# One phase for layer 1's weights, their folding and the sum pass's tables, with transfers on two queues

**Trace summary.** How to read it: one execution, slowest core, us unless ns; L and a number is a source line. 1 busy time by engine, 2 the same in 40 slices (tenths; PEclk the granted TensorE clock), 3 DMA queues, 4 the chain that set the end, 5 groups by cost and what they waited for, 6 DMA issues and landing times. The chain is left out here.

```text
span 6246.2 us, 121838 instructions
## 1 busy us (share of the span) xinstructions
PE 5227.9 (84%) x23976; PEld 4142.6 (66%) x23977; DVE 3719.3 (60%) x11434; ACT 2592.2 (42%) x6633; POOL 2909.2 (47%) x2298
## 2 busy tenths in 40 slices
PE   1879998899988999889987895977777774999797
PEld 1668887788876888778875674844444443777446
DVE  4846665566655666544437343467777777676573
ACT  2535555455553555534431341122222224995121
POOL 1414444244433444245554000057777772988552
PEclk8989999999999999999999997988888886999898
DMA  7636665366644566356655001269999994994001
GB/s 206 129 81 119 120 121 101 84 121 119 119 92 91 120 120 120 72 114 125 128 99 164 10 0 25 71 215 314 316 318 316 314 317 134 280 271 139 7 1 46
DMA packets 693650, 883.54 MB, mean 141 GB/s; under 512 B 90855, under 2 KB 592631, under 8 KB 692078
## 3 DMA queue, kind: packets, MB, share of 16 engines
q1 hardware_dynamic: 502574, 533.68, 28.1%
q0 software_dynamic: 189600, 334.91, 27.4%
q10 hardware_dynamic: 1312, 13.16, 0.5%
HBM read 590.79 MB, written 290.68 MB: 141 GB/s over the span
## 5 line engine op out<-in xcount | busy, mean ns | idle before, releaser
L1705 POOL DMA_INDIRECT edge_sums<-both_e_comb,both_e_sidx x600 | 956.3, 1594 | 1315.8 <-ACT both_e_comb L1753 758.8
L2282 POOL DMA_INDIRECT scores_rows<-kv_d,scores_idx x832 | 805.5, 968 | 532.9 <-ACT scores_idx L1250 293.2
L2336 PE MATMUL scores_qe_ps<-Q,scores_hotT 125*128 x1664 | 690.6, 505 | 271.2 <-DVE scores_prod L2349 251.5
L2336 PEld LDWEIGHTS scores_qe_ps<-Q,scores_hotT 125*128 125x128 f32 x1664 | 308.6, 231 | 477.1 <-issue 463.5
L785 PE MATMUL both_hid_ps<-both_hbT,m_W 128*128 128x250 f32 x2400 | 613.5, 378 | 6.6 <-ACT both_hbT L683 6.6
L807 PE MATMUL both_ff_ps<-m_W,both_gelu 128*125 128x256 f32 x2400 | 616.4, 379 | 0.4
L1705 POOL DMA_INDIRECT edge_sums<-last_e_comb,last_e_sidx x200 | 318.7, 1594 | 360.4 <-ACT last_e_comb L1753 188.8
L2349 DVE TENSOR_TENSOR scores_prod<-scores_rows,scores_qe_ps 128x256 f32<-128x256 f32 x832 | 349.4, 420 | 192.5 <-DMA scores_rows<-kv_d,scores_idx 159.8
L807 PEld LDWEIGHTS both_ff_ps<-m_W,both_gelu 128*125 128x125 f32 x2400 | 425.6, 187 | 53.4 <-ACT both_gelu L707 1.6
L2306 ACT COPY scores_hotT<-scores_turned_ps 125x128 f32<-125x128 f32 x832 | 220.5, 265 | 574.9 <-PE scores_qe_ps L2336 555.7
L1283 POOL TENSOR_TENSOR sum_wr<-sum_rows,MK_SC 128x528 f32<-128x528 f32 x330 | 390.4, 1212 | 147.0 <-DMA sum_rows<-v_tiles_d 118.0
(11 more groups left out here) (650 smaller groups left out, 11184.1 us busy)
## 6 DMA issues: line engine op xcount, KB each, us to landing
sum_rows<-v_tiles_d SPq DMA_DIRECT2D x440, 264.0 KB, 3.5
v_tiles_d<-scores_rows SPq DMA_DIRECT2D x832, 132.0 KB
both_e_rows<-xn_d SPq DMA_DIRECT2D x600, 128.0 KB, 4.5
both_e_srow<-src_steps SPq DMA_DIRECT2D x75, 512.0 KB, 6.3
last_e_rows<-xn_d SPq DMA_DIRECT2D x200, 128.0 KB, 4.7
both_qin<-q_d SPq DMA_DIRECT2D x75, 250.0 KB
q_d<-both_q SPq DMA_DIRECT2D x75, 250.0 KB
scores_rows<-kv_d,scores_idx POOLq DMA_INDIRECT x832
```

The lines of the kernel that those rows point to most:

```text
L1705: pool.indirect_dma_start(self.acc[u % REPLICAS], bass.IndirectOffsetOnAxis(ap=self.sidx[:, b, u:u + 1], axis=0), self.comb[:, b % self.de ...
L2282: pool.indirect_dma_start(rows[:, u, :], None, kv_d, bass.IndirectOffsetOnAxis(ap=idx[:, u // 4, u % 4:u % 4 + 1], axis=0)).then_inc(ring[ ...
L2336: pe.matmul(qe[:, u % 4, 0:D], hotT[:, u % 2, :], tile_of(Q, n[u % 4]), start=True, stop=True).then_inc(s["q_ps"], 1)
```

**Starting point.**

| what | value |
|---|---|
| time, median of 3 (lowest, highest) | 6260.31 us (6257.9, 6260.82) |
| the profiled execution's own time | 6247.93 us |
| its span in the profile | 6246.2 us |
| granted TensorE clock, mean of the span | 0.927 |
| TensorE matmul busy | 5227.9 us (84%) |
| VectorE busy | 3719.3 us (60%) |

**Task.**

```python
k = (h @ Wk.T + bk).reshape(n, H, DK)
q = (h @ Wq.T + bq).reshape(n, H, DK)
v = (h @ Wv.T + bv).reshape(n, H, DK)
k = jnp.einsum('nhd,hde->nhe', k, rel_att)
v = jnp.einsum('nhd,hde->nhe', v, rel_msg)
score = jnp.einsum('ehd,ehd->eh', q[dst], k[src]) * rel_pri / sqrt_dk
m = jax.ops.segment_max(score, dst, num_segments=n)
ex = jnp.exp(score - m[dst])
z = jax.ops.segment_sum(ex, dst, num_segments=n)
agg = jax.ops.segment_sum(v[src] * (ex / z[dst])[:, :, None], dst, num_segments=n)
trans = agg.reshape(n, D_OUT) @ Wa.T + ba
alpha = jax.nn.sigmoid(skip)
return trans * alpha + h * (1.0 - alpha)
```

**Patch.**

`sum_tables` is gone, and `Layer1.prepare` makes everything in one phase. SyncE issues the steps' tables, the attention blocks, the four weights and biases and the stores; ScalarE issues the gains, alpha, the message blocks and the mixer's two weights, then takes the exponential and copies the folded weights out of PSUM, which has two banks each for weights and biases in place of one. VectorE interleaves the tables' arithmetic with the folding's. Large temporaries of the tables lie in `buf` (`MK_SC`), passed as `spare`, which is first written in the projection. The phase has 26 semaphores; the three had 22 together.

```diff
--- before
+++ after
-def sum_tables(nc, G, T):
...
-    def prepare(self, nc, G, ctx, T):
+    def prepare(self, nc, G, ctx, T, spare):
...
-        with ExitStack() as tmp:
...
-            fold(nc, G, "l1_fold", [
...
+        A, ident = G["A"], G["ident"]
+        heads, folds = D // HEAD, 4
+        c_d, b_d = G["dram"]("sum_pack_d", [SUM_BLOCKS, 128], I32), G["dram"]("sum_tile_d", [SUM_BLOCKS, 128], I32)
+        place_d, rel_d = G["dram"]("places", [1, STEP_COLS], I32), G["dram"]("sum_targets", [EP, PACK, SUM_BLOCKS * 128])
+        G["sum_packs"], G["sum_tiles"], G["sum_targets"], G["places"] = c_d, b_d, rel_d, place_d
+        packs = G["dst_tiles"].rearrange("(c k) e -> c (k e)", k=PACK)
+        sems = dict(iota=0, steps=0, link=0, made=0, rel=0, targets=0, stored=0, placed=0, read=0,
+                    clear=0, att=0, msg=0, pri=0, rest=0, exp=0, alpha=0, scales=0, turned=0, spread=0, ps=0, out=0, row=0,
+                    **{f"load{n}": 0 for n in range(folds)})
+        with phase(nc, "l1prep", sems) as (block, s, sb, ps):
+            att, msg, scale, gain = (sb(n, [128, HALVES, 128]) for n in ("att", "msg", "scale", "gain"))
+            pri, alpha = sb("pri", [128, HALVES]), sb("alpha", [128, 1])
+            W = [sb(f"W{n}", [128, HALVES, D]) for n in range(folds)]
+            bc = [sb(f"b{n}", [128, HALVES]) for n in range(folds)]
+            bb = [sb(f"bb{n}", [128, HALVES, TP]) for n in range(folds)]
+            jobs = [(A["L1_gnn_Wq"], A["L1_gnn_bq"], scale, self.WqT[:], self.bq[:]),
+                    (A["L1_gnn_Wk"], A["L1_gnn_bk"], att, self.WkT[:], self.bk[:]),
+                    (A["L1_gnn_Wv"], A["L1_gnn_bv"], msg, self.WvT[:], self.bv[:]),
+                    (A["L1_gnn_Wa"], A["L1_gnn_ba"], gain, self.WaT[:], self.ba[:])]
+            wide = ETILES // PACK
+            ends, gotf, rel = spare[:, 0:ETILES], spare[:, 1024:2048], spare[:, 2048:3072]
+            less, every, last, cf = (spare[:, 3072 + 512 * k:3072 + 512 * k + wide] for k in range(4))
+            gotf, rel = (t.rearrange("p (k e) -> p k e", k=k) for t, k in ((gotf, SUM_BLOCKS), (rel, PACK)))
+            ci, si = sb("ci", [128, wide], I32), sb("si", [128, SUM_BLOCKS], I32)
+            sf, c, b, first = (sb(n, [128, SUM_BLOCKS]) for n in ("sf", "c", "b", "first"))
+            c_i, b_i, k_i = (sb(n, [128, SUM_BLOCKS], I32) for n in ("c_i", "b_i", "k_i"))
+            got = sb("got", [128, SUM_BLOCKS, PACK * EP], I32)
+            ef, nf, more = (sb(n, [1, STEP_COLS]) for n in ("ef", "nf", "more"))
+            place = sb("place", [1, STEP_COLS], I32)
+            tq, tp, psW, psb = ps("tq"), ps("tp", PACK), ps("W", 2), ps("b", 2)
+            def blocks_of(table, k):
+                c, r = divmod(k, 128 // HEAD)
+                rows = slice(r * HEAD, (r + 1) * HEAD)
+                return table[rows, c, rows], rows, c
+            @block.gpsimd
+            def _(pool):
+                pool.iota(ci[:], [[1, wide]], base=1, channel_multiplier=0).then_inc(s["iota"], 1)
+                pool.iota(si[:], [[128, SUM_BLOCKS]], base=0, channel_multiplier=1).then_inc(s["iota"], 1)
+                pool.wait_ge(s["made"], 1)
+                for k in range(SUM_BLOCKS):
+                    pool.indirect_dma_start(got[:, k, :], None, packs, bass.IndirectOffsetOnAxis(ap=k_i[:, k:k + 1], axis=0)
+                                            ).then_inc(T["packs_gathered"], 16)
+                pool.wait_ge(T["packs_gathered"], 16 * SUM_BLOCKS)
+            @block.sync
+            def _(sp):
+                sp.dma_start(ends, G["last_steps"].to_broadcast([128, ETILES])).then_inc(s["steps"], 16)
+                for dst, src in ((T["n"], G["step_nodes"]), (T["e"], G["step_edges"])):
+                    sp.dma_start(dst[:], src.rearrange("(a k) p -> a (k p)", a=1)).then_inc(s["steps"], 16)
+                sp.wait_ge(s["clear"], 1)
+                for k in range(heads):
+                    sp.dma_start(blocks_of(att, k)[0], A["L1_gnn_rel_att"][k]).then_inc(s["att"], 16)
+                for n, (Wd, bd, _, _, _) in enumerate(jobs):
+                    sp.dma_start(W[n][:], Wd.rearrange("(c p) i -> p c i", p=128)).then_inc(s[f"load{n}"], 16)
+                    sp.dma_start(bc[n][:], bd.rearrange("(c p) -> p c", p=128),
+                                 allow_slow_non_contiguous=True).then_inc(s[f"load{n}"], 16)
+                sp.wait_ge(s["made"], 1)
+                for table, made in ((c_d, c_i), (b_d, b_i)):
+                    sp.dma_start(table.rearrange("k p -> p k"), made[:], allow_slow_non_contiguous=True).then_inc(s["stored"], 16)
+                sp.wait_ge(s["placed"], 1)
+                sp.dma_start(place_d, place[:]).then_inc(s["stored"], 16)
+                sp.wait_ge(s["read"], PACK)
+                sp.dma_start(rel_d, rel).then_inc(s["stored"], 16)
+                sp.wait_ge(s["stored"], 64)
+            @block.scalar
+            def _(act):
+                for k in range(heads):
+                    _, rows, c = blocks_of(att, k)
+                    act.dma_start(pri[rows, c:c + 1], A["L1_gnn_rel_pri"][k:k + 1].rearrange("(a d) -> a d", a=1)
+                                  .to_broadcast([HEAD, 1]), allow_slow_non_contiguous=True).then_inc(s["pri"], 16)
+                act.dma_start(alpha[:], A["L1_gnn_skip"].rearrange("(a d) -> a d", a=1).to_broadcast([128, 1]),
+                              allow_slow_non_contiguous=True).then_inc(s["pri"], 16)
+                act.wait_ge(s["clear"], 2)
+                for k in range(heads):
+                    act.dma_start(blocks_of(msg, k)[0], A["L1_gnn_rel_msg"][k]).then_inc(s["msg"], 16)
+                act.dma_start(self.Wm[:], A["L1_mix_W_qkv"].rearrange("(c p) n -> p c n", p=128)).then_inc(s["rest"], 16)
+                act.dma_start(self.Wmo[:, 0, :], A["L1_mix_W_out"]).then_inc(s["rest"], 16)
+                act.wait_ge(s["pri"], 16 * (heads + 1))
+                act.activation(alpha[:], alpha[:], ACT.Exp, scale=-1.0).then_inc(s["exp"], 1)
+                for n, (_, _, _, out, _) in enumerate(jobs):
+                    act.wait_ge(s["ps"], n + 1)
+                    act.copy(out, psW[:, n % 2, :].rearrange("p (m o) -> p m o", m=HALVES)).then_inc(s["out"], 1)
+                act.wait_ge(s["rest"], 32)
+            @block.vector
+            def _(v):
+                count = [0]
+                def link(ins):
+                    count[0] += 1
+                    ins.then_inc(s["link"], 1)
+                    v.wait_ge(s["link"], count[0])
+                v.memset(att[:], 0.0).then_inc(s["clear"], 1)
+                v.memset(msg[:], 0.0).then_inc(s["clear"], 1)
+                v.memset(every, 1.0)
+                v.wait_ge(s["iota"], 2)
+                v.tensor_copy(sf[:], si[:])
+                link(v.tensor_copy(cf, ci[:]))
+                v.tensor_scalar(T["src"][:], T["src"][:], float(NODES - 1), None, ALU.min)
+                v.wait_ge(s["steps"], 48)
+                link(v.tensor_tensor(last, ends.rearrange("p (c k) -> p c k", k=PACK)[:, :, PACK - 1], cf, ALU.subtract))
+                for k in range(SUM_BLOCKS):
+                    link(v.scalar_tensor_tensor(out=less, in0=last, scalar=sf[:, k:k + 1], in1=every,
+                                                op0=ALU.is_lt, op1=ALU.mult, accum_out=c[:, k:k + 1]))
+                link(v.tensor_scalar(c[:], c[:], float(PACKS - 1), None, ALU.min))
+                link(v.tensor_tensor(b[:], sf[:], c[:], ALU.subtract))
+                link(v.tensor_scalar(b[:], b[:], float(NT - 1), None, ALU.min))
+                v.tensor_scalar(first[:], b[:], float(TP), None, ALU.mult)
+                v.tensor_scalar(c_i[:], c[:], float(PACK), None, ALU.mult)
+                v.tensor_copy(b_i[:], b[:])
+                link(v.tensor_copy(k_i[:], c[:]))
+                v.sem_inc(s["made"], 1)
+                v.wait_ge(s["exp"], 1)
+                link(v.tensor_scalar(alpha[:], alpha[:], 1.0, None, ALU.add))
+                link(v.reciprocal(alpha[:], alpha[:]))
+                v.tensor_scalar(self.keep_h[:], alpha[:], -1.0, 1.0, ALU.mult, ALU.add)
+                for k in range(HALVES):
+                    v.tensor_scalar(gain[:, k, :], ident[:], alpha[:], None, ALU.mult)
+                    d = v.tensor_scalar(scale[:, k, :], ident[:], pri[:, k:k + 1], HEAD ** -0.5, ALU.mult, ALU.mult)
+                d.then_inc(s["scales"], 1)
+                for n in range(folds):
+                    v.wait_ge(s[f"load{n}"], 32)
+                    for k in range(HALVES):
+                        d = v.tensor_scalar(bb[n][:, k, :], G["ones"][:, 0:TP], bc[n][:, k:k + 1], None, ALU.mult)
+                    d.then_inc(s["spread"], 1)
+                v.tensor_copy(ef[:], T["e"][:])
+                link(v.tensor_copy(nf[:], T["n"][:]))
+                v.memset(more[:], 0.0)
+                link(v.tensor_scalar(nf[:], nf[:], float(ETILES), None, ALU.add))
```

(83 more changed lines are left out.)

**After the run.** Change in run time: -0.63%.

The changed kernel takes 6219.66 us, the median of 4 runs (6213.41 to 6225.01), against 6259.1 us for the kernel before; the ratio is 0.9937 with a 95% interval of 0.9922 to 0.9953, which is 29 to 49 us less. The prediction was 6224 us.

What follows compares the result with a forecast made beforehand. No engine was taken as the limit, but three serial chains of issue, landing and short steps. Their 69.5 us less 33.6 us for the merged phase saves 36 us, giving 6224 us, range 6214 to 6236 us.

Steps and rivals of the forecast that it cites:

- the saving comes off the end one for one: Three serial phases before the projection: the program is serial around them, so what their 69.5 us lose shortens the whole time.
- The granted clock behind the change: Later stages, TensorE busy for 5227.9 us: a granted clock 1% lower would add up to 52 us, ending at 6276 us.
- the merged phase takes 33.6 us from its first transfer: Merged phase: VectorE's work and waits end at 30 us, then the store and the phase's end take 3.6 us.
- The exponential: ScalarE, merged phase: ready 13 to 14 us after the start, about 6 us after VectorE has the pack indices.
- The end of the phase: End of the merged phase: the store and the phase's end take 3.6 us before the projection.
- VectorE's end: VectorE, merged phase: done at 30 us, from 20 of work, 2 and 6 of waits, and 2 of small waits.
- VectorE's own work: VectorE, merged phase: 22.5 us of work less four copies of about 0.7 us moved to ScalarE, some 20 us.
- the first loads: VectorE, start of the merged phase: waits of about 2 us for the first loads.
- the small waits between the steps: VectorE, merged phase: 2 us more for small waits between dependent steps.
- a colder TensorE: Projection's start: with four semaphores more it may take 1 or 2 us back; fewer barriers give as much.
- the gathers end 20.4 us after the phase's start: Tables' chain: gathers end at 20.4 us, targets stored 4.5 later, next work 3.6 after; 28.5 us as the minimum.
- the 36 us that had been put: Whole change: the three phases' 69.5 us less 33.6 us for the merged phase saves 36 us.

Runs made afterwards that it cites:

- the execution in which the bias took 3.6: Changed kernel with VectorE's work on the fourth bias moved behind the first two bias rows; one run of 6215.28 us, stretch 34.1 us.

**Why the prediction was right, and where its steps were off.**

**The main cause.** The change saves time mainly because three chains that each spent most of their time waiting now wait at the same time; of 32.5 us this gives about 22. From the last statistics instruction ahead of them to the projection behind them the kernel took 70.7 us before and 38.2 us after. VectorE, the busiest engine there, had 22.5 us of work in 70 us before and has 19.9 us in 37 us after. With the tables put back into a phase of their own that stretch took 54.4 us (ratio of times to before 0.9958), so laying the tables beside the rest gives 16.2 us. The other 16.4 us are overlap only in part. In the traces of that kernel and of the one before, 5.8 us come from loading the weights while the gains and alpha are made ready, 6.4 us from an exponential that waits for fewer transfers, issued on two queues, and 6 us from the folding's own chain (14.6 us before, 8.6 us then), which got a second PSUM bank and copies on ScalarE; a tables' phase longer by 1.3 us and the phase's end take off some. The sum in the prediction had the move of the copies, but not the second bank. No run leaves out the bank or the copies alone, so what they are worth once the tables lie beside them is open.

**It is not the second queue.** With all transfers on SyncE's queue the merged phase kept the whole gain: 6213.15 against 6251.29 us, ratio 0.9939 against 0.9937 for the changed kernel, and 35.0 us for the stretch. The three old phases with 17 transfers moved to ScalarE's queue gained 5.7 us in the stretch, ratio of times 0.9991 (0.9981 to 1.0). This agrees with the Trainium skill, DMA: Bandwidth & Descriptors, section "Issuing engines are not separate DMA queues": transfers of different engines run on the same 16 DMA engines, and issuing on several saves issue time alone.

**Nor the phases' ends.** Three phases without work in front of the merged one cost 1.05 us each. In the kernel before, 3.6, 0.9 and 1.6 us lie between the last work or store of a phase and the first work behind it, 6.1 us in all, and the one end that is left takes 4.1 us (4.4 from the issue of the last store). So the ends give 2 of the 32.5 us.

**Predicted: the saving comes off the end one for one.** Right within what can be measured. The stretch fell by 32.5 us, the time by 29 to 49 us (39.4 us between the medians). The granted clock behind the change, named as the way to a slower kernel, did not fall: it is 0.89 from the start of the projection to the end in both traces. In the first 20 us of the projection it is lower, 0.84 against 0.91, as was feared, but all that lies behind the change took 2360.4 us against 2362.9.

**Predicted: the merged phase takes 33.6 us from its first transfer.** It took 36.1. Three terms were off by the most:

- The exponential was put 13 to 14 us after the start, by an issue of up to 0.67 us for each of 19 transfers on ScalarE, 12.7 us. They took 9.7 us; the first eight took 3.69, 0.46 each. A load of ScalarE's function table of 1.28 us, which had no term of its own, and the exponential came behind them. VectorE had its result after 11.2 us, and its wait was 3.3 us and not 6.
- A wait for the fourth bias was not in the sum at all. It took 6.2 us of VectorE's time: the bias landed 11.2 us after its issue, where the other three took about 3 to 4.
- The end of the phase, from the targets' store on, took 4.4 us and not 3.6.

VectorE's end was put at 30 us, and the targets' store, which follows its copies, was issued at 31.7. The bias's 6.2 us less the 2.7 us by which the wait for the exponential was shorter make 3.5. The rest was put a little too high: VectorE's own work at 20 us (19.2), the first loads at 2 (1.6) and the small waits between the steps at 2 (some 1.5), together 1.7 us.

Ahead of the first transfer, where the sum of 33.6 us begins, the changed kernel spends 0.9 us more (2.15 us from the last statistics instruction in place of 1.27), with 26 semaphores to clear in place of 10. The prediction had put 1 or 2 us for this and for a colder TensorE, and set as much against them for fewer barriers.

**Predicted: the gathers end 20.4 us after the phase's start, so the tables' chain alone takes 28.5 us, and the merged phase can't be shorter.** The numbers were read rightly, but they are no property of the gathers. They lay behind two stores of 512 elements of 4 bytes each, which are issued at the same moment. Where only those stores were moved behind the places' store, the gathers landed 4.0 us after their issue (median) in place of 9.1, and VectorE began on the gathered packs 18.9 us after the start without a wait. In the six traces with the stores among the gathers these took 9.1 to 10.0 us, in the two without 4.0 and 4.8, so the stores are the cause. For the fourth bias, issued 0.5 us ahead of the stores, this isn't shown. VectorE's wait for it fell from 6.2 to 0.2 us in that run, where it landed after 5.8 us, but with the stores in their old place it landed after 11.2, 7.4 and 3.6 us in three executions. What makes it long in one execution and short in another is open. How the stores hold up other transfers is not settled: 1,057 packets under 512 bytes were through within 4 us, and behind them 18 larger packets kept the DMA engines busy for 92.5% of 4 us. The Trainium skill says in DMA: Bandwidth & Descriptors, section "Specifications", that below 512 bytes a DMA engine reads, modifies and writes. No run here separates that from other reasons. The Trainium skill says on the same page, in "Queues, rings and completion order", that the count of a finished transfer lands only after the earlier writes of that DMA engine, whatever queue they came from. This fits a load on ScalarE's queue, the mixer's output weight, that took 10.9 us to land in the changed kernel, 4.9 us with the stores moved, and 10.5 us in the execution in which the bias took 3.6; it was not tested by itself.

Moving the stores did not make the stretch shorter (39.4 us), because the store of the targets, 512 KB, then ran behind them: 12.1 us from its issue to the projection in place of 4.4.

**Where the forecast was lucky.** The terms that were too short, 7 us with the bias's wait as the largest, and those that were too long, 4.5 us, cancelled but for 2.5 us. The bias's wait also varied: 6.2 us in one execution, and 2.4 us in one with the same instructions in the merged phase. And the time came out 4.3 us below the forecast although the stretch fell by less than the 36 us that had been put; the four runs of the changed kernel lie between 6213.4 and 6225.0 us, so how near the forecast came says little about its terms.

**What to carry to other kernels.**

Phases that are chains of issue, landing and short dependent steps should be laid side by side, and the merged length is priced by the busiest engine's own work plus the waits that still find it with nothing to do. A chain's own structure, such as the banks it goes back and forth between, is worth a term of its own; here it was 6 us. A second issuing queue is worth what the issue itself holds up, here 5.7 us in the three old phases and nothing once the chains overlap. Stores of single 4-byte elements belong where no transfer that something waits for is in flight or follows at once; with one queue they came 5.7 us after the last gather's issue and 8.5 us ahead of the targets' store, and neither was held up.

**What the runs showed of the hardware that was not expected.**

- Two stores of 512 elements of 4 bytes about doubled the landing time of the gathers issued with them (9.1 to 10.0 us against 4.0 and 4.8), and made a 512 KB store behind them end a phase after 12.1 us in place of 4.4.
- A transfer of 1 KB issued 0.5 to 0.7 us ahead of them landed after 3.6, 7.4 and 11.2 us in three executions.
- ScalarE issued eight small transfers in 3.69 us, 0.46 each, and SyncE eight in 3.57; the 0.67 us seen at the start of the kernel was for one of 6425 KB.
- A phase without work, with 8 semaphores, cost 1.05 us.
- With the same instructions ahead of the stretch, its start lies between 3810.9 and 3820.4 us in the eight traces.
